# A graph attention layer on one core: TensorE runs both signs' sums in one go, with packing and transposes behind them

### What is the reference?

```python
def reference(x, adj, W, a):            # x 8192x64 float32, adj 8192x8192 int32
    h = jnp.maximum(_layernorm(x, axis=-1), 0.0)
    Wh = h @ W                          # 8192x64
    e = (Wh @ a[:64, 0])[:, None] + (Wh @ a[64:, 0])[None, :]
    e = jnp.where(e > 0, e, 0.2 * e)    # leaky ReLU of an outer sum
    scores = jnp.where(adj > 0, e, -9e15)
    h_prime = softmax(scores, axis=1) @ Wh
    return x + elu(h_prime)
```

### Which lines change?

In a granule TensorE did: sums of the negative sign, packing, sums of the positive sign, turning, the merging of a round's end if there is one, denominators. It now does: both sums, the merging if there is one, packing, denominators, turning. The amount of work is unchanged.

```diff
                     if c == 0 and not first:
                         pe.wait_ge(acc_dve, b * 2 + (h - 1))
                     sums(b, c, h, 1)
-                    if within(packing) and not (first and i == 0):
-                        for part in range(2):
-                            pack(packing, pq, part)
                     if c == 0 and not first:
                         pe.wait_ge(round_read, b * 2 + (h - 1))
                     if first and i == 1:
                         pe.wait_ge(mean_in, 1)
                     sums(b, c, h, 0)
-                    if first and i == 0:
-                        for part in range(2):
-                            pack(packing, pq, part)
-                    if within(packing):
-                        turn(packing, pq)
                     if i == GR - 1:
                         end_round(b, 0)
                     if i == 0 and not first:
                         end_round(b - 1, 1)
+                    if within(packing):
+                        for part in range(2):
+                            pack(packing, pq, part)
                     weigh_rows(b, c, h)
+                    if within(packing):
+                        turn(packing, pq)
```

### What does the profiler show before the change?

One profiled execution on the slowest core, in us unless ns is written; L12 is line 12 of the kernel. 1 busy time (PEld: TensorE's weight loads), 2 busy tenths in 40 slices (PEclk: granted clock), 3 DMA queues, 4 the chain that ended last, 5 costly groups with the idle time before them and its releaser, 6 DMA issues.

```text
span 777.3 us, 14622 instructions
## 1 busy us (share of the span) xinstructions
PE 726.3 (93%) x5892; PEld 340.3 (44%) x5892; DVE 726.2 (93%) x1276; ACT 678.1 (87%) x434; POOL 38.9 (5%) x56
## 2 busy tenths in 40 slices
PE   2666998999999999999999999999999999999993
PEld 2632433354444544454445544544445444554442
DVE  4899999999999999999999999999999999999953
ACT  3899999798999899989999899979999899979501
POOL 2100000000000003000100002000100000000100
PEclk9997999999999999999999999999999999999997
DMA  8989999999999999999999999999999999997100
GB/s 238 421 323 401 365 386 391 345 380 365 375 410 420 400 384 402 413 421 368 411 410 419 387 384 406 419 420 360 396 410 419 393 378 408 421 420 266 29 1 16
DMA packets 45893, 279.47 MB, mean 360 GB/s; under 512 B 11008, under 2 KB 11136, under 8 KB 13056
## 3 DMA queue, kind: packets, MB, share of 16 engines
q1 hardware_dynamic: 43392, 270.57, 87.5%
q0 software_dynamic: 2288, 7.87, 2.8%
q10 hardware_dynamic: 144, 0.07, 0.0%
HBM read 276.33 MB, written 2.16 MB: 358 GB/s over the span
## 4 chain that ended last, share of the span: by engine, by line
PE 79%; DVE 1%; DMA 1%; ACT 1%; issue 1%; POOL 0%; ACTq 0%; POOLq 0%; DVEq 0%
PE bank L927 52%; PE bank L936 13%; PE bank L852 7%; PE bank L950 4%; PE bank L862 2%; PE bank L952 1%; DMA rows<-sd_rows 1%; ACT signs L396 1%; DVE feat L656 0%; DVE big L725 0%; ACT below L462 0%; POOL out_x L374 0%; DVE big L730 0%; DVE big L747 0%; DVE big L740 0%
## 5 line engine op out<-in xcount | busy, mean ns | idle before, releaser
L396 ACT ACTIVATE signs<-ring,sc 128x4096 fp8e4<-128x4096 int32 x128 | 474.7, 3709 | 0.0
L927 PE MATMUL bank<-masks,feat 128*128 128x512 fp8e4 x2048 | 467.4, 382 | 2.0 <-issue 2.0
L927 PEld LDWEIGHTS bank<-masks,feat 128*128 128x128 f16 x2048 | 191.3, 98 | 270.9 <-issue 60.7
L665 DVE TENSOR_SCALAR below<-rows,neg_d 128x1024 uint8<-128x1024 f32 x416 | 280.6, 750 | 3.4
L692 DVE SCALAR_TENSOR_TENSOR masks<-nibbles,below 128x512 int32<-128x512 int32 x256 | 159.5, 684 | 3.7 <-ACT below L462 2.7
L698 DVE SCALAR_TENSOR_TENSOR masks<-nibbles,masks 128x512 int32<-128x512 int32 x256 | 159.2, 682 | 0.0
L936 PE MATMUL bank<-masks,den_w 128*2 128x512 fp8e4 x2048 | 122.3, 380 | 0.0
L462 ACT ACTIVATE below<-rows,sd 128x1024 int8<-128x1024 f32 x96 | 106.6, 1148 | 5.9 <-DMA rows<-sd_rows 5.9
L852 PE MATMUL bank<-signs,weigh 128*32 128x512 fp8e4 x1024 | 68.3, 383 | 10.6 <-ACT signs L396 7.8
L403 ACT ACTIVATE packs<-bank,sc 128x512 uint16<-128x512 f32 x64 | 43.7, 683 | 34.2 <-PE bank L852 34.0
L936 PEld LDWEIGHTS bank<-masks,den_w 128*2 128x2 f16 x2048 | 42.7, 83 | 52.7 <-issue 1.4
(11 more groups left out here) (117 smaller groups left out, 248.9 us busy)
## 6 DMA issues: line engine op xcount, KB each, us to landing
ring<-in_adj SPq DMA_DIRECT2D x128, 2048.0 KB, 12.3
rows<-sd_rows POOLq DMA_DIRECT2D x7, 512.0 KB, 11.1
feat<-in_x SPq DMA_DIRECT2D x4, 512.0 KB, 5.6
big<-in_x POOLq DMA_DIRECT2D x8, 256.0 KB, 8.7
out_x<-big POOLq DMA_DIRECT2D x8, 256.0 KB, 7.4
sd_rows<-sdT ACTq DMA_DIRECT2D x1, 64.0 KB, 7.4
w<-in_L_gnn_W SPq DMA_DIRECT2D x2, 16.0 KB, 3.0
a<-in_L_gnn_a SPq DMA_DIRECT2D x2, 0.2 KB, 2.3
```

Of the source, the lines that this page charges most:

```text
L396: nc.scalar.activation(signs_p[:, s % 2], slots[:, s], ACT.Sign, bias=minus_half, saturate=False).then_inc(signed, 1)
L665: ins = nc.vector.tensor_scalar(below8[:, below0(c) + t, :], s_rows[:, n], neg_d[:, j:j + 1], 120.0, ALU.is_le, ALU.mult)
L927: nc.tensor.matmul(acc[k][h][:, :], feats[:, k, tile_of(c, t), :], masks8[:, h, k, t, :], start=(c == 0 and t == 0), stop=(c == NC - 1 and ...
```

### What were the times without the change?

| what | value |
|---|---|
| median time of 3 runs | 778.58 us (777.81 to 779.55) |
| the profiled execution | 779.01 us, span 777.3 us |
| mean granted TensorE clock | 0.98 of full |
| TensorE matmul busy | 726.3 us (93%) |
| VectorE busy | 726.2 us (93%) |
| ScalarE busy | 678.1 us (87%) |
| sums (L927) | 2048 matmuls, 467.4 us |
| denominators (L936) | 2048 matmuls, 122.3 us |
| packing (L852) | 1024 matmuls, 68.3 us |
| turning (L862) | 256 transposes, 25.0 us |
| signs (L396) | 128 activations, 3709 ns each |

### Did it help?

Change in run time: +7.0%.

The changed kernel took 833.29 us (median of 6 runs, 829.15 to 837.01) against 779.47 us (777.81 to 780.27) of the kernel before on the same chip: a ratio of 1.0696, 95% interval 1.066 to 1.0733. It is 54 us slower; the prediction was 798 us with a range up to 808.

A forecast was written before the change was run, and what follows sets the result against it. The prediction took TensorE to set the pace. From 778.6 us it added 28 for waits at rounds' ends and took off 6 for switching, less a little overlap: 798 us, range 783 to 808.

The forecast's parts named there:

- Waits before the merging: At a round's end TensorE waits for ScalarE's copies, 1.6 then 2.4 us: 4 us a round, 28 us over seven.
- Switching saved: On TensorE packing and denominators now follow each other, saving 0.1 us a granule, 6 us over some 60 granules.
- The clock: TensorE's clock behind its waits at a round's end: the prediction had no term for it.
- VectorE's lead: In ordinary granules ScalarE's compares come 3.4 us later, eating VectorE's lead over TensorE and part of the switching gain.
- The way to the other side: TensorE does not stall at rounds' ends, ScalarE catching up before; saved switches alone count, about 771 us; faster 0.12.

### Why was the prediction right in its direction and wrong in its size?

The prediction said slower, 798 us; measured were 833.3 against 779.5. The main cause: ScalarE's fixed list of work starts at the packing, the change put the packing 3.4 us later in each granule and behind the merging at a round's end, and so two things that ScalarE makes for others came too late, the accumulator copies for TensorE's merging and the third comparison for VectorE's masks. Shown by this: with TensorE's order left as changed and only ScalarE's copies and comparisons moved to earlier places, the kernel took 781.9 us, which gives 51 of the 54 us back.

- **Waits before the merging: right.** Forecast were 1.6 and 2.4 us a round; the trace after has 1.52 and 2.56, with ScalarE's copy as what ended them. In three of the seven rounds the second wait was only 1.5 us, so all 14 come to 25.4 us; 28 were forecast.
- **Switching saved: right in kind, sized at half of what it was.** An estimate of 0.1 us a granule was given; an undisturbed granule went from 10.15 to 9.94 us. The packing takes 0.87 us up to the next segment instead of 0.98, the turning 0.23 instead of 0.31. A granule with merging went from 12.77 us to 12.51 where it waited for nothing, with ScalarE's copies moved up. Together that is about 1.8 us a round.
- **The clock: the step that failed.** The sum had no term for it: it took TensorE to go on at full speed once a wait ended. In the trace after, the stretch from merging to turning took 8.76 us at a granted clock of 0.61 where it takes 5.48 at 1.00, 3.3 us, and 21.3 us over the seven rounds. With the waits filled by matmuls that nobody reads, the merging began as late, the clock's price behind the mergings fell to 3.3 us in all, and the kernel took 815.4 us instead of 833.3. The Trainium skill, page "TensorE: Matmul & The Clock Gate", section "HAM oscillation — how this bites in real kernels", tells of a kernel whose matmuls start throttled after each wait for data. The trace here agrees that half the clock goes with waiting, 0.61 over the 8.76 us behind a wait of 2.56 us for ScalarE, but not on the moment: the first merging matmuls behind the wait ran at full speed (0.66 us a group) and the fall came some 1.4 us later.
- **VectorE's lead: the other step that failed, named but priced at nearly nothing.** The prediction said that later comparisons eat VectorE's lead and part of the gain. VectorE in fact waited 47.3 us for them (2.7 before), the lead was used up, and TensorE waited 0.63 and 0.77 us for masks in the round looked at; with the restarts around these waits the two granules took 10.80 and 10.87 us instead of 9.94, 1.8 us in that round. Over the whole execution TensorE waited 14.2 us for masks, and not at all in the kernel before.
- **The ledger of one round (one of the three longest).** Less 1.8 for switching; plus 1.8 at the first merging (12.51 to 14.30 us), 6.1 at the second (12.51 to 18.62, of which 2.6 wait and 3.3 clock), 1.8 for masks: 7.9 us. The forecast had 4.0 less 0.9, three. The whole of the profiled execution, 50 us slower, comes out in the same way, as an estimate: 25.4 us of waits for the copies, 21.3 of clock and 14.2 of waits for masks, with some 4 us for starting again behind the waits, less some 14 for switching, about 51.
- **The way to the other side** that was named was ScalarE catching up before the round's end (the saved 6 us alone would have given 772.6 us; the prediction says about 771). ScalarE did catch up with TensorE, and it did not help: before the last granule of a round it stood idle for 0.42 us until the packing was there. From then its list takes 10.4 us up to the copies, as long as a granule, and they came 1.5 us late for the merging all the same.

The two delays hide one another. With the copies alone moved up the kernel took 816.6 us, since TensorE, free at the merging, then stood 3.56 us a round (24.9 us in seven) for a bank that the late VectorE had not read; with the comparisons alone moved it took 844.4 us, since the waits before the merging stayed at 1.35 and 3.59 us. Judged by one such run, either would have looked like a small matter or none.

What stays open: what decides whether the clock falls behind a given wait. Counted over the mergings of seven rounds each in the traces of the changed kernel and of the five with only the order of the copies, comparisons or packing edited, a stretch behind a merging lost time to the clock in 0 of 35 cases with no wait ahead, 3 of 21 with a wait of 0.26 to 0.54 us, 5 of 17 with 1.3 to 1.6 us and 11 of 11 with 2.4 to 3.6 us. Longer waits brought it down more often, but waits of one and the same length, 1.52 us, did so in some rounds and not in others; no run here varied the length alone.

### What carries over to other kernels?

When an instruction moves on one engine, look for the engine whose fixed list of work starts from it, and shift that whole list by the same amount: everything that it makes for others comes later too. Price a wait of TensorE with the slower work behind it, read from a stretch at either clock; here a wait of 2.56 us cost 5.8 with the 3.3 us of half clock behind it, and one of 1.52 us cost 4.8 in three of seven rounds and little more than itself in the others. And where two late deliveries meet, cure both before judging either: one alone gave 17 us or minus 11, both together 51.

### What did the runs show of the hardware?

- Useless matmuls made the kernel faster: 17 more a round, with the merging starting no earlier, took the time from 833.3 to 815.4 us.
- The merging's small matmuls (64 columns and 2) do not lower the clock when they follow other work at once: it was 1.00 from merging to turning in both granules shown of the kernel with copies and comparisons moved (5.37 and 5.38 us), and the time from merging to the next sums was 5.6 us behind all 14 mergings. In the kernel that packs ahead of the merging, after a wait of 0.54 us the clock was 0.97 in the merging and 0.52 in the denominators behind it, which took 3.43 us instead of 1.83; that happened in two of seven rounds, with the same wait ahead in all seven.

```profile
412.50:417.87 5.37, 5.37 (x73) 1.00 1.02 426
425.01:430.39 5.38, 5.38 (x74) 1.00 1.00 413
```

```profile
423.11:425.92 2.81, 2.81 (x24) 0.97 1.01 420
425.92:429.35 3.43, 3.43 (x34) 0.52 1.01 420
```

(PE busy, clock, DMA share, GB/s; first the kernel with both edits on ScalarE, then the one with the packing ahead of the merging.)
- Transfers were not what slowed the kernel down, though they ran slower: 404 GB/s from 300 to 400 us before, 371 after. The queue that issues them waited for ScalarE's signs for 641.6 us before and 693.1 after, and the share of time in which the DMA engines were busy fell from 1.00 to 0.94.
